# Convolution and both FFNs: another order for the weight splits, skip term through PSUM and TensorE, router columns in one unit's products

### What is the reference?

```python
def _L0_xattn_ref(v, k, bias, x1, x2, num_heads):   # v: normalized x; x1 = x2 = ctx
    vr, x1r, x2r = (a.reshape(B, H, num_heads, L) for a in (v, x1, x2))
    kv = vr[:, :, :, None, :] * x2r[:, :, None, :, :]
    y = irfft(rfft(kv, n=2 * L) * rfft(k, n=2 * L)[None, :, None, None, :])[..., :L]
    y = y + kv * skip                                # skip: bias, (H, num_heads)
    return einsum('bhijl,bhil->bhjl', y, x1r).reshape(B, D, L)
...
# FFN 0: shared gated part with a sigmoid gate, and 8 experts, top 2 of a softmax
out = shared * sigmoid(x @ shared_gate_w.T)
for e in range(8):
    out = out + w_e[:, None] * (silu_and_mul(x @ w13[e].T) @ w2[e].T)
...
# FFN 1: shared gated part, and 64 experts, top 6 of a sigmoid, at most 128 tokens per expert
scores = sigmoid(x_flat @ w_gate)
```

### Which lines change?

- Convolution, VectorE: `z`, then the sum into `mixed_t`, then the weight split (before: `z`, split, sum). VectorE splits chunks 0 to 11, GpSimd 12 to 15; GpSimd's last two wait for the normalized first sequence.
- Skip term: the products are formed in PSUM, in place, over the transposed input; `U` is formed in four parts at groups 4, 6, 8 and 10. Matmuls with the identity (`turn_back`) bring `U` into banks 0 to 3 and add `R` at the end, in place of four VectorE additions and the transposes.
- Fills: only `q_blocks` is filled at the start; the others are filled in FFN 0, one per sequence.
- FFNs: the router's columns stand behind the first unit's columns in the weights and go through its matmuls (362 columns in FFN 0, 192 in FFN 1, where the shared part is now unit 0). Unit 0 of the next sequence takes the place of R; D2 moves behind it, and X ahead of D1 in FFN 0. The waits of X for the router's results are gone. The logits are read from bank 0.

```diff
@@ -45,9 +44,9 @@
 TOP0, TOP1, CAP = 2, 6, 128
 ROUTE0 = E0 + 2
 ROUTE1 = E1
-WCOLS = KC * UPW + KT * C + KC * ROUTE1
+UPW = 2 * HIDDEN + ROUTE1
+WCOLS = KC * UPW + KT * C
 DOWN_AT = KC * UPW
-ROUTE_AT = DOWN_AT + KT * C
 WCHUNK = WCOLS // 16
...
@@ -214,8 +214,10 @@
         a_xt, a_vt = sem("a_xt"), sem("a_vt")
         a_kv, a_y, a_zread, a_red = sem("a_kv"), sem("a_y"), sem("a_zread"), sem("a_red")
         a_skip, a_u, a_rt, a_res = sem("a_skip"), sem("a_u"), sem("a_rt"), sem("a_res")
-        a_rsum = sem("a_rsum")
-
+
+
+        def first_chunk(h):
...
@@ -260,26 +262,29 @@
             for i in range(0, GROUPS // 2):
                 for par in range(2):
                     h = 2 * i + par
-                    split_hi(act, par, i + 1, bass.ds(h * WCHUNK, WCHUNK))
+                    split_hi(act, par, i + 1, first_chunk(h))
 
         def mixer_gpsimd(pool):
             for half in range(2):
                 pool.wait_ge(a_var, half + 1)
                 four = slice(4 * half, 4 * half + 4)
                 pool.tensor_tensor(rstd[:, four], veps[:, four], mhalf[:, four], ALU.pow).then_inc(a_rstd, 1)
-            attn.constants_gpsimd(pool, range(2, 7))
             pool.wait_ge(a_vt, 4)
             pool.wait_ge(in_ctx, 16)
             for i in range(0, GROUPS // 2):
                 for par in range(2):
                     h = 2 * i + par
 
-                    if h == 10:
+                    if h in (4, 6, 8, 10):
+                        n = h // 2 - 2
+                        two = slice(2 * n, 2 * n + 2)
                         pool.wait_ge(a_skip, 1)
                         pool.tensor_tensor(
-                            U[:].rearrange("p k b (h j) -> p (k b h) j", j=GI),
-                            CTXT[:].rearrange("p k b (h j) -> p (k b h) j", j=GI),
-                            SK[:].unsqueeze(2).to_broadcast([P, KC * NSEQ * GROUPS, GI]), ALU.mult).then_inc(a_u, 1)
+                            U[:, :, two, :].rearrange("p k b (h j) -> p k (b h) j", j=GI),
+                            CTXT[:, :, two, :].rearrange("p k b (h j) -> p k (b h) j", j=GI),
+                            SK[:].rearrange("p (k b h) -> p k b h", k=KC, b=NSEQ)[:, :, two, :].rearrange(
+                                "p k b h -> p k (b h)").unsqueeze(3).to_broadcast([P, KC, 2 * GROUPS, GI]),
+                            ALU.mult).then_inc(a_u, 1)
                     pool.wait_ge(a_y, h + 1)
                     grid = "p m (b j i) -> p (m b) j i"
                     v = VT[:, :, :, bass.ds(h * GI, GI)].rearrange("p m b i -> p (m b) i")
@@ -288,10 +293,18 @@
                         KV[:, par].rearrange(grid, b=NSEQ, i=GI),
                         v.unsqueeze(2).to_broadcast([P, KC * NSEQ, GI, GI]),
                         k.unsqueeze(3).to_broadcast([P, KC * NSEQ, GI, GI]), ALU.mult).then_inc(a_kv, 1)
-            for n, h in enumerate(DOWN_CHUNKS):
-                split_lo(pool, h + 1, bass.ds(h * WCHUNK, WCHUNK), down_lo)
+            for n, h in enumerate(LATE_STEPS):
+                split_lo(pool, h + 1, first_chunk(h), down_lo)
                 if n == 1:
                     ffn0.norm.gpsimd(pool, FIRST)
+                    pool.wait_ge(ffn0.norm.xn_ready, 1)
+
+        def turn_back(pe, what, n, first):
+
+            for at in range(4):
+                mm = pe.matmul(ps[:, n, at * P:(at + 1) * P], what[:, at % KC, 2 * n + at // KC, :], ident[:],
+                               start=first and at == 0, stop=not first and at == 3, skip_group_check=True)
+            return mm
 
         def mixer_tensor(pe):
...
@@ -314,13 +327,12 @@
                     pe.matmul(y0, T[:, par, 0:P], KV[:, par, 0, :], start=True, stop=True)
                     pe.matmul(y1, T[:, par, P:C], KV[:, par, 0, :], start=True, stop=False)
                     pe.matmul(y1, T[:, par, 0:P], KV[:, par, 1, :], start=False, stop=True).then_inc(a_y, 1)
+                    if h in (5, 7, 9, 11):
+                        pe.wait_ge(a_u, (h - 3) // 2)
+                        turn_back(pe, U, (h - 5) // 2, True)
+            pe.wait_ge(a_red, GROUPS)
             for n in range(4):
-                pe.wait_ge(a_rsum, n + 1)
-                for b2 in range(2):
-                    for lb in range(KC):
-                        at = b2 * C + lb * P
-                        mm = pe.transpose(ps[:, n, at:at + P], R[:, lb, 2 * n + b2, :], ident[:])
-                mm.then_inc(a_rt, 1)
+                turn_back(pe, R, n, False).then_inc(a_rt, 1)
 
         def mixer_vector(dve):
             st = Steps(dve, a_steps, 0)
...
@@ -348,18 +360,22 @@
             dve.tensor_copy(before[:], before_f[:]).then_inc(consts, 1)
 
             dve.wait_ge(in_ctx, 16)
-            dve.wait_ge(a_xt, 4)
-            for half in range(2):
-                four = slice(4 * half, 4 * half + 4)
-                dve.wait_ge(a_vt, 2 * half + 2)
-                st.mark(dve.tensor_tensor(U[:, :, four, :], VT[:, :, four, :], CTXT[:, :, four, :], ALU.mult))
+            raw = ps[:, 0:4, :].rearrange("p n (k s) -> p n k s", k=KC)
+            keys = CTXT[:].rearrange("p k (n b) s -> p n k (b s)", n=4)
+            for n in range(4):
+                dve.wait_ge(a_xt, n + 1)
+                dve.wait_ge(a_vt, n + 1)
+                st.mark(dve.tensor_tensor(raw[:, n], raw[:, n], keys[:, n], ALU.mult))
             st.wait()
-            flat = "p k b s -> p (k b) s"
-            st.mark(dve.tensor_tensor(U[:].rearrange(flat), U[:].rearrange(flat),
-                                      bias_b[:].unsqueeze(1).to_broadcast([P, KC * NSEQ, TOK]), ALU.mult))
+            flat = ps[:, 0:4, :].rearrange("p n (kb s) -> p (n kb) s", s=TOK)
+            st.mark(dve.tensor_tensor(flat, flat, bias_b[:].unsqueeze(1).to_broadcast([P, KC * NSEQ, TOK]), ALU.mult))
             st.wait()
-            dve.tensor_reduce(SK[:], U[:].rearrange("p k b (h j) -> p (k b h) j", j=GI), AX_X, ALU.add
-                              ).then_inc(a_skip, 1)
+            for n in range(4):
+                ins = dve.tensor_reduce(
+                    SK[:].rearrange("p (k b h) -> p k b h", k=KC, b=NSEQ)[:, :, 2 * n:2 * n + 2, :].rearrange(
+                        "p k b h -> p k (b h)"),
+                    ps[:, n, :].rearrange("p (k bh j) -> p k bh j", k=KC, j=GI), AX_X, ALU.add)
+            ins.then_inc(a_skip, 1)
             for i in range(0, GROUPS // 2):
                 for par in range(2):
                     h = 2 * i + par
...
@@ -370,17 +386,11 @@
                         Z[:, par].rearrange(grid, b=NSEQ, i=GI),
                         ps[:, 4 + 2 * par:6 + 2 * par, :].rearrange(grid, b=NSEQ, i=GI),
                         x1.unsqueeze(2).to_broadcast([P, KC * NSEQ, GI, GI]), ALU.mult).then_inc(a_zread, 1)
-
-                    if h not in DOWN_CHUNKS:
-                        split_lo(dve, h + 1, bass.ds(h * WCHUNK, WCHUNK), chunk_lo)
                     dve.wait_ge(a_zread, 2 + h + 1)
                     dve.tensor_reduce(R[:, :, :, bass.ds(h * GI, GI)].rearrange("p l b j -> p (l b) j"),
                                       Z[:, par].rearrange(grid, b=NSEQ, i=GI), AX_X, ALU.add).then_inc(a_red, 1)
-            dve.wait_ge(a_u, 1)
-            dve.wait_ge(a_red, GROUPS)
-            for n in range(4):
-                two = slice(2 * n, 2 * n + 2)
-                dve.tensor_tensor(R[:, :, two, :], R[:, :, two, :], U[:, :, two, :], ALU.add).then_inc(a_rsum, 1)
+                    if h not in LATE_STEPS:
+                        split_lo(dve, h + 1, first_chunk(h), chunk_lo)
             dve.wait_ge(gates_ready, 2)
             for n in range(4):
                 dve.wait_ge(a_rt, n + 1)
@@ -389,10 +399,9 @@
                 if n == 0:
                     dve.wait_ge(a_res, 1)
                     ffn0.norm.stats(dve, FIRST)
-                if n == 1:
                     ffn0.norm.aggregate(dve, FIRST)
                     ffn0.norm.variance(dve, FIRST)
-                if n == 2:
+                if n == 1:
                     ffn0.norm.scale(dve, FIRST)
 
 
...
@@ -448,18 +457,20 @@
                 self.res, self.rsteps, self.pread = sem(f"{tag}_res"), sem(f"{tag}_rsteps"), sem(f"{tag}_pread")
                 if layer == 0:
 
-                    self.units = [(2 * I0 * n, 2 * I0, I0 * n, I0) for n in range(12)]
+                    self.units = [(2 * I0 * n + ROUTE1 * (n > 0), 2 * I0, I0 * n, I0) for n in range(12)]
                     self.need = [3, 6, 9, 12, 12]
-                    self.order = ["u0", "u1", "u2", "u3", "u4", "T0", "u5", "u6", "u7", "T1", "u8", "D0", "u9",
-                                  "u10", "T2", "u11", "D1", "X", "T3", "D2", "T4", "R", "D3", "D4"]
+                    self.order = ["u1", "u2", "u3", "u4", "T0", "u5", "u6", "u7", "T1", "u8", "D0", "u9",
+                                  "u10", "T2", "u11", "X", "D1", "T3", "T4", "R", "D2", "D3", "D4"]
                     self.tg = 1
                     self.nroute = ROUTE0
                 else:
```

(99 more changed lines are left out.)

### What does the profiler show before the change?

The page is one execution under the profiler, slowest core; times in us unless marked ns, Lnnn a source line. Parts: engine busy times, 40 slices in busy tenths (PEclk is TensorE's granted clock), DMA queues, the critical chain, the costliest instruction groups (busy, mean ns, idle before and its releaser), DMA issues.

```text
span 709.6 us, 13834 instructions
## 1 busy us (share of the span) xinstructions
PE 632.9 (89%) x5344; PEld 512.7 (72%) x5344; DVE 441.1 (62%) x1435; ACT 312.2 (44%) x607; POOL 187.4 (26%) x224
## 2 busy tenths in 40 slices
PE   2776679999999985689999999999949999999998
PEld 1222369999999974467777777777637888888887
DVE  6999954555555443556877968868534544555543
ACT  2111134444444424156575674765523444344442
POOL 7656450000000003204233252341122212332222
PEclk9999879999999997579999999999977999999999
DMA  5344210000000000011121121211200000000000
GB/s 192 97 149 123 62 59 2 1 1 1 1 1 0 2 15 19 7 34 47 38 73 48 46 73 40 53 44 51 57 24 1 8 9 1 8 9 8 8 9 8
DMA packets 20641, 25.36 MB, mean 36 GB/s; under 512 B 2528, under 2 KB 16224, under 8 KB 20320
## 3 DMA queue, kind: packets, MB, share of 16 engines
q1 hardware_dynamic: 20576, 24.47, 12.1%
HBM read 19.75 MB, written 1.05 MB: 29 GB/s over the span
## 4 chain that ended last, share of the span: by engine, by line
PE 64%; DVE 24%; ACT 4%; POOL 2%; issue 2%; DMA 2%; SPq 0%; DVEq 0%; ACTq 0%
PE ps L83 17%; PE ps L85 15%; PE ps L84 15%; PE ps L651 4%; DVE ps L1347 3%; PE ps L1087 3%; DVE xn_then_rope L1370 3%; DVE w_lo L227 3%; DVE mixed_t L377 3%; DVE z L369 3%; PE ps L1031 3%; PE ps L1048 2%; DVE row_max L1344 2%; PE ps L1068 2%; PE ps L1071 2%
## 5 line engine op out<-in xcount | busy, mean ns | idle before, releaser
L83 PE MATMUL ps<-w_hi,xt_hi 128*128 128x352 f32 (+4 forms) x368 | 133.1, 362 | 3.2 <-DVE xt_lo L484 1.9
L85 PE MATMUL ps<-w_hi,xt_lo 128*128 128x352 f32 (+4 forms) x368 | 127.3, 346 | 0.0
L84 PE MATMUL ps<-w_lo,xt_hi 128*128 128x352 f32 (+4 forms) x368 | 127.3, 346 | 0.0
L610 ACT ACTIVATE silu_gate<-ps 128x176 f32<-128x176 f32 (+1 forms) x168 | 56.6, 339 | 141.1 <-PE ps L85 140.8
L83 PE MATMUL ps<-w_hi,hidden_t_hi 128*128 128x256 f32 (+1 forms) x272 | 81.9, 301 | 0.0
L1267 ACT ACTIVATE probs<-ps 128x1024 f32<-128x1024 f32 x64 | 65.7, 1026 | 36.3 <-PE ps L1071 35.7
L83 PEld LDWEIGHTS ps<-w_hi,xt_hi 128*128 128x128 f32 x368 | 71.0, 193 | 11.0 <-DVE xt_lo L484 2.7
L1344 DVE TENSOR_REDUCE row_max<-ps 128x2 f32<-128x256 f32 x128 | 53.4, 417 | 39.3 <-PE ps L1048 38.7
L84 PE MATMUL ps<-w_lo,hidden_t_hi 128*128 128x256 f32 (+1 forms) x272 | 76.2, 280 | 0.0
L85 PE MATMUL ps<-w_hi,hidden_t_lo 128*128 128x256 f32 (+1 forms) x272 | 76.2, 280 | 0.0
L85 PEld LDWEIGHTS ps<-w_hi,xt_lo 128*128 128x128 f32 x368 | 71.0, 193 | 6.0
(11 more groups left out here) (170 smaller groups left out, 1292.8 us busy)
## 6 DMA issues: line engine op xcount, KB each, us to landing
w_raw<-in_w_ffn SPq DMA_DIRECT2D x32, 404.0 KB, 3.3
q_blocks<-q_t SPq DMA_DIRECT2D x64, 48.0 KB
toeplitz<-in_toep SPq DMA_DIRECT2D x16, 128.0 KB, 2.0
residual<-in_x SPq DMA_DIRECT2D x2, 512.0 KB, 4.5
ctx_t<-in_ctx_t SPq DMA_DIRECT2D x1, 1024.0 KB, 6.9
wa_raw<-in_w_attn SPq DMA_DIRECT2D x1, 1024.0 KB, 4.8
out<-residual SPq DMA_DIRECT2D x8, 128.0 KB, 1.7
mask_q<-in_mask_q SPq DMA_DIRECT2D x8, 64.0 KB, 2.3
```

The source lines that it names most:

```text
L83: pe.matmul(out, hi, w_hi, start=first, stop=False)
L84: pe.matmul(out, hi, w_lo, start=False, stop=False)
L85: return pe.matmul(out, lo, w_hi, start=False, stop=last)
L610: act.activation(self.silu_of(u), self.parts(u)[0], ACT.Silu).then_inc(self.silu, 1)
```

### What were the times without the change?

| | |
|---|---|
| time, 3 runs | 709.5, 711.24, 711.25 us |
| the profiled execution's own time | 711.51 us, span 709.6 us |
| TensorE matmul / VectorE / ScalarE / GpSimd busy | 632.9 / 441.1 / 312.2 / 187.4 us |
| VectorE busy, 26 to 72 us | 46.00 of 46.00 us |
| TensorE busy, 26 to 72 us | 30.94 of 46.00 us |
| TensorE busy, 106 to 264 us (FFN 0) | 156.69 of 158.00 us |
| TensorE busy, 532 to 709.6 us (FFN 1) | 173.21 of 177.60 us |
| granted TensorE clock over the span (share of full) | 0.954 |

### Faster or slower?

Change in run time: -2.8%.

The kernel after takes 691.28 us (median of 4 runs, 688.41 to 692.18) against 710.56 us before: a ratio of 0.9723, 95% interval 0.9691 to 0.9755. The stated range of 680 to 698 us holds it. The profiled executions (691.39 and 711.51 us) divide as follows; each border is the start or end of an instruction that both traces have.

What follows compares the result with a forecast made beforehand. VectorE was taken to bound the kernel up to the first FFN unit, TensorE in both FFNs. Gains of 6.5 + 7 + 2.5 + 8 = 24 us, less about 1, gave 688 us, range 680 to 698.

Steps and rivals of the forecast that it cites:

- the slowing beside GpSimd: VectorE: half speed or less beside GpSimd at the start; a convolution weight split meeting GpSimd's product ends 0.85 us after it.
- the convolution: With the sum ahead of the split, a step takes about 3.5 us in place of 4.1; twelve steps give 7 us.
- the start: Skip term in PSUM 7 us in place of 10.3, normalization about 3 us shorter without fills; 6.5 us in all.
- the tail: End of convolution: skip sums become matmuls and GpSimd waits for the normalization; about 2.5 us together.
- the router: FFNs: six 10-column matmuls cost 0.67 us per sequence, next to nothing inside a unit; some 9 us, less about 1 for transposes.
- The feared stalls: FFNs: last unit's chain or router's hold on bank 0 stalls TensorE about 2 us in each of 15 sequences.
- this rival: Not faster: those stalls, and convolution waiting for matrices and matmuls, leave about 713 us; within 0.3% 0.02, slower 0.03.
- the price: A slightly later attention-weight load takes about 1 us off the gain.

### Why was the prediction right, and where its sizes missed?

The main cause of the gain is work that left the two engines which set the pace in turn. VectorE sets it up to FFN 0, and its serial stretch to the end of the first normalized FFN input is 13.5 us shorter (91.37 to 77.82 us), mostly since its instructions are slowed less beside GpSimd's: with the weight split alone put back between product and sum the kernel took 5.1 us longer, and with the skip term alone put back over SBUF 3.1 us longer. TensorE sets it in the FFNs, which are 7.2 us shorter in the two traces, since the small router matmuls left it: with these alone put back the kernel took 701.14 us in place of 691.28, 9.9 us longer (7.8 us of it in the FFNs, by the two traces). A later first sequence of FFN 0 takes 1.4 us back.

**Right for the weight split, too wide for VectorE as a whole: the slowing beside GpSimd.** The prediction read one split that ended 0.85 us after GpSimd's product. That held for all eleven splits of the kernel before that met a product of GpSimd (0.85 to 0.87 us), and in the runs: with the split put back between product and sum, splits took 1.4 to 2.3 us, ended 0.85 us behind the product, and the kernel took 696.39 us in place of 691.28. With the split still there and GpSimd's product cut to half, the step was 3.61 us, as in the new order. The split, with two inputs in SBUF, took 0.91 us alone and up to 2.31 us met. But the prediction also has VectorE at the start "at half speed or less wherever GpSimd works beside it", and that is too wide: there the product with the bias took 3.93 us, against 2.30 over PSUM in the kernel after, which is 0.59 of the speed, and the skip term's sum, with one input, took 2.29 us beside a product of GpSimd, against 2.48 us over PSUM in the kernel after, and in the convolution `z`, with one input in PSUM, and the sum, with one input, keep 1.21 us beside GpSimd's products. Nor did every instruction with one input in SBUF keep its time: the normalization reads one tensor from SBUF, and the first one of FFN 0 took 1.97 us beside GpSimd's split and 0.41 us without it. What decides between them is not shown.

**Right in kind, missed in size: the convolution.** The step that failed is "a step should take about 3.5 us in place of 4.1; twelve such steps give 7 us". The step takes 3.61 us, since GpSimd's product follows TensorE's result and still reaches into every second split (0.91 and 1.3 us in turn). And before, only eleven steps were slow; in the twelfth the split ran behind GpSimd's last product and already took 0.91 us, so that step went from 3.18 to 3.61 us. The stretch is 5.3 us shorter, not 7.

**Right: the start, somewhat less than 6.5 us.** The two terms of the forecast, 3.3 for the skip term and 3 for the normalization, add up to 6.3. The skip term was forecast at 7 us and takes 7.34 (10.38 before); the eight normalizations end 3.1 us earlier. With the skip term over SBUF again it took 10.39 us and the kernel 694.36. With GpSimd's fills ahead of the convolution again the eight normalizations took 5.99 in place of 2.83 us and the first product came 3.0 us later, though the kernel took 691.52 us, no more than without them: FFN 1 was 2.2 us shorter in that run's trace, in which the clock came back 8.6 us after the last residual of attention, in place of 14.0. The forecast left out that something else could then end last: VectorE has finished the skip term at 19.80 but waits until 20.21 for the first convolution result. TensorE's granted clock averaged 0.66 from 15 to 20 us, and its first pairs of matmuls started 1.84 and 1.41 us apart in place of 0.85. With GpSimd's products halved they started 0.93 and 0.86 us apart, 0.9 us earlier, and the first product did not wait. That the clock alone holds it is not shown: the trace of the kernel before has first pairs 1.84 and 1.70 us apart at a clock that it gives as 1.00. The start gains 5.75 us.

**Right: the tail.** The last sum to the end of the normalized input went from 7.28 to 4.76 us, 1.6 us of it because the normalization takes 0.41 us without GpSimd's split beside it, against 1.97 with it. This part rests on the two traces; it was not run alone.

**Right: the router; its sum was not.** Six matmuls of 10 columns cost the 0.67 us that the prediction read, 0.11 us apart as their weight loads are, and next to nothing inside a unit (a matmul starts 0.16 us after the last with 362 columns as with 352). Taken out of the unit again, and left at the same place in the order, the router's columns made a sequence 0.64 us longer in FFN 0 and 0.62 us in FFN 1. Fifteen sequences at 0.67 us are 10 us, where the prediction said "some 9", and the kernel with these columns in matmuls of their own took 9.9 us longer. The two FFNs together gained 7.2 us and not 10, for two reasons. In FFN 0 the new order itself costs: with it and the router apart FFN 0 took 158.59 us from its stall on, against 157.99 before, so of the 4.4 us of the router 3.8 are left. In FFN 1 the clock, at 0.50 until 14.0 us after the last residual of attention, takes some back, for which the prediction had no term: its six middle periods gained (126.73 - 122.91) / 6 = 0.64 us each, but its first sequence took 31.95 us, against 31.73 before, and its last period is 0.3 us longer (18.73 against 18.46 us). In three other traces with the same code in FFN 1 (the fills ahead, the skip term over SBUF, GpSimd's products halved) the first sequence took 29.4 to 29.8 us and FFN 1 171.4 us in place of 173.6, 5.5 us less than the 176.9 before. How much of the 5.5 us is the router is open, as the clock of the kernel before came back between the two, 11.1 us after the last residual of attention. So FFN 1 gives 3.3 us where about 4 was forecast.

**The feared stalls did not come.** Once FFN 1 has its first input, TensorE waits 0.6 us once for the chosen experts there, and for no transpose; in FFN 0, past its stall, no wait of the kind shows. The 713 us of this rival do not follow from its own terms: 15 stalls of 2 us on the forecast 688 us, without the 7 us of the convolution, make 725 us.

**Right: the price.** The attention weights load 0.9 us later after the normalized input, as the last two residuals now come behind it; with the first fill beside the second sequence's normalization (0.94 us, and 0.41 with the fills ahead again) this makes the 1.4 us that FFN 0's first sequence is longer, where about 1 was forecast.

In all 24 - 1 = 23 us were forecast and 20.0 us measured between the two traces. Of the difference 1.7 us lie in the convolution, 0.75 at the start, 0.4 in the price and 0.8 in the rest of the FFNs; attention gave 0.7 us back, for which nothing was forecast and no cause was looked for.

### What carries over to other kernels?

Where VectorE is the chain, look at the end of each long instruction beside GpSimd's: in the kernel before, splits of 1.28 to 2.31 us all ended 0.85 to 0.87 us after GpSimd's product, where the split alone took 0.91 us. Moving the split by one place gave 5.1 us back, and moving one operand of the skip term's products into PSUM 3.1 us. Narrow matmuls were worth a place in a wider one: six of 10 columns started no closer than the loads of their weights, 0.11 us apart, and ten more columns in a matmul of 352 cost next to nothing. When a change shortens one engine's stretch, look what ends last then: here the first convolution matmuls, and the load behind the residuals. And a change of 2 or 3 us needs more than two medians where the clock differs between executions, as here from 0.958 to 0.965: compare the stretch itself.

### What was not expected of the hardware?

GpSimd is slowed too: with its convolution products cut to half, its skip product takes 1.83 us beside a split of VectorE that was under way (43.17, ending 0.93 us after the split), and in the kernel after the one at 25.38, with no split under way at its start, takes 1.07 us.

At FFN 1's start TensorE's granted clock stayed at 0.50 until 14.0 us after the last residual of attention in the trace of the kernel after, and until 8.6 us after it in that of the kernel with the fills ahead, with the same code of FFN 1; its first sequence took 31.95 against 29.74 us. Two other traces with the fills in FFN 0 took 29.4 and 29.8 us, and one 31.9, so the place of the fills does not decide it by itself. Three executions of the kernel after, at mean granted clocks of 0.958 to 0.960, took 691.18 to 692.18 us, and the one at 0.965 took 688.41. This is as large as the 3.0 us by which the fills delay the first product, and the medians do not show these: 691.28 us without the fills at the front, 691.52 us with them.
